# Routing weights of the last five expert pairs: spread over partitions by DMA instead of by matmul

## The edit

The weights of pairs 0, 1 and 2 are still spread by matmuls. For pairs 3 to 7 VectorE puts four more copies of the 16 weights of each token beside the first ones in comb_hl, so that the four transposes give rows 32 to 95 of ps_route as four copies of each expert's weights. ScalarE copies partitions 32 to 127 to comb_rows in SBUF in two steps, and ten DMAs of 128 KB (SBUF to SBUF) read the four copies of an expert's row and write 64 partitions with it, 16 from each copy. SyncE's queue issues the first expert of each pair, ScalarE's the second, between its other operations. VectorE then multiplies weights * up, and that by silu, which ScalarE now writes in place into the gate's bank. Gate banks are 1, 6, 1, 6, 1, 5, 6, 1, where 1 and 6 alternated before; pair 2 gets its weights after pair 3; five selection matmuls are gone.

```diff
--- before.py
+++ after.py
@@ -16,6 +16,9 @@
 SHARED = PAIRS
 CHUNKS = PAIRS + 1
 LAST = PAIRS - 1
+SELECTED = 3
+H_ORDER = {0: 1, 1: 2, 3: 3, 2: 4, 4: 5, 5: 6, 6: 7}
+ROWS = 2 * E
 REPEAT = OWN // (2 * TILES)
 CHUNK_W = 2 * P
 GU = PAIRS * CHUNK_W + 2 * H
@@ -134,9 +137,11 @@
         comb = sb("comb", [P, TILES, E])
         comb_hl = sb("comb_hl", [P, TILES, P], f32r)
         comb_t = sb("comb_t", [P, OWN], f32r)
-
-
-        silu = [sb(f"silu{c}", [P, OWN]) for c in range(CHUNKS)]
+        comb_rows = sb("comb_rows", [P, OWN])
+        comb_b = {c: sb(f"comb_b{c}", [P, OWN]) for c in range(SELECTED, PAIRS)}
+
+
+        silu = [sb(f"silu{c}", [P, OWN]) if c < SELECTED or c == SHARED else None for c in range(CHUNKS)]
         prod = [sb(f"prod{c}", [P, OWN]) for c in range(PAIRS)]
         hfull = [sb(f"hfull{c}", [P, OWN]) for c in range(CHUNKS)]
         h_hi = [sb(f"h_hi{c}", [P, OWN], f32r) for c in range(PAIRS)]
@@ -156,7 +161,7 @@
 
         ps_y = [bank[0], bank[2]]
         ps_shared = bank[4]
-        ps_gate = [bank[1], bank[6]]
+        ps_gate = [bank[1], bank[6], bank[1], bank[6], bank[1], bank[5], bank[6], bank[1]]
         ps_up = [bank[7], bank[3]]
         ps_route = bank[5]
         ps_comb = bank[4:6]
@@ -169,10 +174,11 @@
             stats2_dve stats2_joint stats2_set rstd2_set norm2_dve norm2_set half_inv_set xf_set xft_ps xft_hi_set xft_lo_set
             gw_dve gw_n2_set gw_inv_set gw_diag_set gwt_ps gwt_dve gwt_set select_set
             gu_hi_set gu_lo_set dn_hi_set dn_lo_set select_zero comb_zero
-            logit_ps half_dve half_logit_set tanh_set route_dve comb_set comb_ps comb_t_set
+            logit_ps half_dve half_logit_set tanh_set route_dve comb_set comb_ps comb_t_set comb_rows_set
             gate_ready up_ready silu_set prod_set comb_ready hfull_set shared_ps silu_shared_set shared_set shared_hi_set h_hi_set
             h_lo_pool h_lo_last shared_lo_set y_ready result_act result_dve stored""".split()
         s = {n: ctx.enter_context(nc.semaphore(n)) for n in names}
+        spread_in = {c: ctx.enter_context(nc.semaphore(f"spread_in{c}")) for c in range(SELECTED, PAIRS)}
         x_loaded = [ctx.enter_context(nc.semaphore(f"x_loaded{k}")) for k in range(PIECES)]
 
         block = ctx.enter_context(nc.Block())
@@ -188,6 +194,9 @@
 
         def tile(t):
             return slice(t * P, (t + 1) * P)
+
+        def rows_of(e):
+            return comb_rows[ROWS + e:ROWS + e + 3 * E + 1:E, :].unsqueeze(1).broadcast_to([4, H // 4, OWN])
 
         def part(k):
 
@@ -204,6 +213,9 @@
             sp.dma_start(dn[:], down_w).then_inc(s["dn_in"], 16)
             sp.wait_ge(s["select_zero"], 1)
             sp.dma_start(select_f[0:2 * E, :], pair_select).then_inc(s["select_in"], 16)
+            sp.wait_ge(s["comb_rows_set"], 2)
+            for c in range(SELECTED, PAIRS):
+                sp.dma_start(comb_b[c][0:H, :], rows_of(2 * c)).then_inc(spread_in[c], 16)
             sp.wait_ge(s["result_dve"], 1)
             sp.dma_start(out[:, piece(1)], result_t[:, piece(1)]).then_inc(s["stored"], 16)
             sp.wait_ge(s["stored"], 32)
@@ -269,10 +281,11 @@
 
             def silu_of(c):
                 act.wait_ge(s["gate_ready"], c + 1)
-                nc.scalar.activation(silu[c][:], ps_gate[c % 2][:], ACT.Silu).then_inc(s["silu_set"], 1)
+                to = silu[c] if c < SELECTED else ps_gate[c]
+                nc.scalar.activation(to[:], ps_gate[c][:], ACT.Silu).then_inc(s["silu_set"], 1)
 
             def high_of(c):
-                act.wait_ge(s["hfull_set"], c + 1)
+                act.wait_ge(s["hfull_set"], H_ORDER[c])
                 nc.scalar.copy(h_hi[c][:], hfull[c][:]).then_inc(s["h_hi_set"], 1)
 
             act.wait_ge(s["half_logit_set"], 1)
@@ -284,11 +297,19 @@
             silu_of(2)
             silu_of(3)
             act.wait_ge(s["comb_ps"], 1)
+            for end in (64, P):
+                nc.scalar.copy(comb_rows[end // 2:end, :], ps_route[end // 2:end, :]).then_inc(s["comb_rows_set"], 1)
+            act.wait_ge(s["comb_rows_set"], 2)
+            act.dma_start(comb_b[3][H:P, :], rows_of(7)).then_inc(spread_in[3], 16)
             nc.scalar.copy(comb_t[:], ps_route[:]).then_inc(s["comb_t_set"], 1)
+            act.dma_start(comb_b[4][H:P, :], rows_of(9)).then_inc(spread_in[4], 16)
             act.wait_ge(s["shared_set"], 1)
             nc.scalar.copy(h_shared[0:H, :], hfull[SHARED][0:H, :]).then_inc(s["shared_hi_set"], 1)
+            act.dma_start(comb_b[5][H:P, :], rows_of(11)).then_inc(spread_in[5], 16)
             high_of(0)
+            act.dma_start(comb_b[6][H:P, :], rows_of(13)).then_inc(spread_in[6], 16)
             silu_of(4)
+            act.dma_start(comb_b[7][H:P, :], rows_of(15)).then_inc(spread_in[7], 16)
             high_of(1)
             for c in range(5, LAST):
                 silu_of(c)
@@ -577,6 +598,16 @@
                 nc.vector.tensor_tensor(hfull[c][:], prod[c][:], ps_comb[c % 2][:], ALU.mult).then_inc(s["hfull_set"], 1)
 
 
+            def weighted_up(c):
+                dve.wait_ge(s["up_ready"], c + 1)
+                dve.wait_ge(spread_in[c], 32)
+                nc.vector.tensor_tensor(prod[c][:], comb_b[c][:], ps_up[c % 2][:], ALU.mult).then_inc(s["prod_set"], 1)
+
+            def closed(c):
+                dve.wait_ge(s["prod_set"], c + 1)
+                dve.wait_ge(s["silu_set"], c + 1)
+                nc.vector.tensor_tensor(hfull[c][:], prod[c][:], ps_gate[c][:], ALU.mult).then_inc(s["hfull_set"], 1)
+
             def shared_product():
                 dve.wait_ge(s["silu_shared_set"], 1)
                 nc.vector.tensor_tensor(hfull[SHARED][0:H, :], silu[SHARED][0:H, :], ps_shared[H:P, :],
@@ -615,27 +646,28 @@
             nc.vector.tensor_tensor(comb[:], chosen[:], scale, ALU.mult).then_inc(s["route_dve"], 1)
             dve.wait_ge(s["route_dve"], 6)
             nc.vector.tensor_tensor(comb_hl[:, :, E:2 * E], comb[:], word(comb_hl[:, :, 0:E]),
-                                    ALU.subtract).then_inc(s["comb_set"], 1)
+                                    ALU.subtract)
+            copies = word(comb_hl[:, :, ROWS:ROWS + 4 * E]).rearrange("p t (k e) -> p t k e", k=4)
+            nc.vector.tensor_copy(copies, comb[:].unsqueeze(2).broadcast_to([P, TILES, 4, E])).then_inc(s["comb_set"], 1)
             product(0)
             shared_product()
             product(1)
             product(2)
             share(0)
             share(1)
-            for c in range(3, LAST):
-                product(c)
-                share(c - 1)
-            share(LAST - 1)
-
+            weighted_up(3)
+            closed(3)
+            share(2)
+            for c in range(4, LAST):
+                weighted_up(c)
+                closed(c)
+
+            weighted_up(LAST)
+            dve.wait_ge(s["prod_set"], PAIRS)
             dve.wait_ge(s["silu_set"], PAIRS)
-            dve.wait_ge(s["comb_ready"], PAIRS)
-            nc.vector.tensor_tensor(prod[LAST][:], silu[LAST][:], ps_comb[LAST % 2][:],
-                                    ALU.mult).then_inc(s["prod_set"], 1)
-            dve.wait_ge(s["up_ready"], PAIRS)
-            dve.wait_ge(s["prod_set"], PAIRS)
             for p in range(2):
                 nc.vector.tensor_tensor(hfull[LAST][:, piece(p)], prod[LAST][:, piece(p)],
-                                        ps_up[LAST % 2][:, piece(p)], ALU.mult).then_inc(s["hfull_set"], 1)
+                                        ps_gate[LAST][:, piece(p)], ALU.mult).then_inc(s["hfull_set"], 1)
             for p in range(2):
                 dve.wait_ge(s["h_hi_set"], PAIRS + p)
                 nc.vector.tensor_tensor(h_lo[LAST][:, piece(p)], hfull[LAST][:, piece(p)],
@@ -788,9 +820,11 @@
             def gate_of(c):
 
                 pe.wait_ge(s["gu_lo_set"], c + 1 if c < 5 else c + 2)
-                if c >= 2:
+                if 2 <= c < 5:
                     pe.wait_ge(s["silu_set"], c - 1)
-                split_product(ps_gate[c % 2][:], c * CHUNK_W).then_inc(s["gate_ready"], 1)
+                elif c >= 5:
+                    pe.wait_ge(s["hfull_set"], {5: 2, 6: H_ORDER[3], 7: H_ORDER[4]}[c])
+                split_product(ps_gate[c][:], c * CHUNK_W).then_inc(s["gate_ready"], 1)
 
             def up_of(c):
                 if c >= 2:
@@ -866,20 +900,15 @@
             select_of(2)
             up_of(4)
             gate_of(5)
-            select_of(3)
             up_of(5)
             down_of(SHARED)
             down_of(0)
             gate_of(6)
-            select_of(4)
             up_of(6)
-            select_of(5)
             down_of(1)
             gate_of(7)
-            select_of(6)
             down_of(2)
             down_of(3)
-            select_of(7)
             up_of(7)
             down_of(4)
             down_of(5)
```

## What the kernel has to compute

```python
logits = _l2norm(xf) @ _l2norm(gate_w).T
scores = jax.nn.sigmoid(logits)
topk_scores, topk_idx = jax.lax.top_k(scores, K)
topk_w = topk_scores / jnp.sum(topk_scores, axis=-1, keepdims=True)
combine = jnp.sum(jax.nn.one_hot(topk_idx, E, dtype=xf.dtype) * topk_w[..., None], axis=1)
g = jnp.einsum('nd,edh->neh', xf, w_gate)
u = jnp.einsum('nd,edh->neh', xf, w_up)
y = jnp.einsum('neh,ehd->ned', jax.nn.silu(g) * u, w_down)
routed = jnp.einsum('ned,ne->nd', y, combine)
shared = jax.nn.silu(xf @ sw_gate) * (xf @ sw_up) @ sw_down
return (routed + shared).reshape(b, l, d)
```

## The kernel as it stood

| what | value |
|---|---|
| time, median of 3 (lowest to highest) | 48.77 us (48.52 to 51.07) |
| the profiled execution: its own time, its span | 48.74 us, 46.9 us |
| TensorE busy | 40.5 us (86%) |
| VectorE busy | 31.7 us (67%) |
| GpSimd busy | 27.4 us (58%) |
| ScalarE busy | 22.8 us (49%) |
| granted TensorE clock of the eight cores | 0.99 to 1.00 |
| 30 to 42 us: TensorE, GpSimd, VectorE, ScalarE busy | 12.00, 11.76, 8.01, 6.24 us |
| store of 128 KB at the end, from issue to landing | 2.0 us |

### Its profile

One profiled execution on the slowest core, in us unless ns is written; L12 is line 12 of the kernel. 1 busy time (PEld: TensorE's weight loads), 2 busy tenths in 40 slices (PEclk: granted clock), 3 DMA queues, 4 the chain that ended last, 5 costly groups with the idle time before them and its releaser, 6 DMA issues.

```text
span 46.9 us, 754 instructions; the slowest of 8 cores (46.1 to 46.9 us)
## 1 busy us (share of the span) xinstructions
PE 40.5 (86%) x232; PEld 30.4 (65%) x232; DVE 31.7 (67%) x120; ACT 22.8 (49%) x45; POOL 27.4 (58%) x36
## 2 busy tenths in 40 slices
PE   0999907799998979996999999999999999999500
PEld 0333304479954667493999878868898889899300
DVE  2206798659349999999716999899960975386300
ACT  0075088644307999403306849549712949233200
POOL 4950649201999072092490039999999999990000
PEclk9999999999999999999999999999999999999999
DMA  0489999975000000000000000000000000000060
GB/s 0 93 255 146 235 298 236 304 284 213 11 0 0 0 0 0 7 0 0 14 0 0 0 0 0 0 0 0 0 0 0 0 0 0 14 0 0 0 216 7
DMA packets 1667, 2.74 MB, mean 58 GB/s; under 512 B 336, under 2 KB 1248, under 8 KB 1664
## 3 DMA queue, kind: packets, MB, share of 16 engines
q1 hardware_dynamic: 1056, 2.29, 17.7%
q10 hardware_dynamic: 608, 0.40, 2.8%
HBM read 2.44 MB, written 0.26 MB: 57 GB/s over the span
## 4 chain that ended last, share of the span: by engine, by line
PE 60%; DVE 20%; DMA 7%; ACT 3%; issue 3%; POOL 2%; POOLq 0%
PE bank L764 9%; PE bank L760 9%; PE bank L761 8%; DMA xin<-x 7%; PE bank L670 5%; PE bank L833 4%; PE bank L807 4%; PE bank L829 4%; PE bank L830 4%; PE bank L676 4%; DVE bn L378 3%; DVE xf L524 3%; DVE att L507 2%; DVE gw_diag L467 2%; PE bank L665 2%
## 5 line engine op out<-in xcount | busy, mean ns | idle before, releaser
L654 PE MATMUL bank<-warm 128*128 128x512 bf16 x32 | 9.8, 440 | 1.1 <-DVE warm L372 1.1
L366 POOL TENSOR_TENSOR h_lo<-hfull,h_hi 128x512 fp32r<-128x512 f32 x7 | 8.8, 1296 | 0.1
L760 PE MATMUL bank<-xft_hi,gu_hi 128*128 128x512 f32 (+1 forms) x20 | 7.4, 373 | 0.0
L761 PE MATMUL bank<-xft_hi,gu_lo 128*128 128x512 f32 (+1 forms) x20 | 7.1, 361 | 0.0
L334 POOL TENSOR_TENSOR gu_lo<-gu,gu_hi 128x256 fp32r<-128x256 f32 (+1 forms) x9 | 6.1, 697 | 1.5 <-ACT gu_hi L259 1.4
L764 PE MATMUL bank<-xft_lo,gu_hi 128*128 128x512 f32 (+1 forms) x20 | 7.0, 365 | 0.0
L654 PEld LDWEIGHTS bank<-warm 128*128 128x128 bf16 x32 | 3.5, 115 | 4.6 <-issue 2.2
L272 ACT ACTIVATE silu<-bank 128x512 f32<-128x512 f32 x8 | 4.8, 595 | 3.1 <-PE bank L764 3.0
L577 DVE TENSOR_TENSOR hfull<-prod,bank 128x512 f32<-128x512 f32 x7 | 4.7, 682 | 2.2 <-PE bank L807 2.2
L276 ACT CAST h_hi<-hfull 128x512 fp32r<-128x512 f32 x7 | 4.2, 618 | 2.0 <-DVE hfull L577 1.9
L572 DVE TENSOR_TENSOR prod<-silu,bank 128x512 f32<-128x512 f32 x7 | 4.8, 685 | 0.1
(11 more groups left out here) (123 smaller groups left out, 81.5 us busy)
## 6 DMA issues: line engine op xcount, KB each, us to landing
gu<-gate_up SPq DMA_DIRECT2D x1, 576.0 KB, 8.3
dn<-down_w SPq DMA_DIRECT2D x1, 576.0 KB, 9.3
gu<-gate_up SPq DMA_DIRECT2D x1, 512.0 KB, 7.2
xin<-x ACTq DMA_DIRECT2D x2, 128.0 KB, 4.1
xin<-x SPq DMA_DIRECT2D x2, 128.0 KB, 4.0
select_f<-pair_select SPq DMA_DIRECT2D x1, 128.0 KB, 9.2
out_t<-result_t ACTq DMA_DIRECT2D x1, 128.0 KB, 2.0
out_t<-result_t SPq DMA_DIRECT2D x1, 128.0 KB, 2.0
```

The source lines that it names most:

```text
L366: nc.gpsimd.tensor_tensor(h_lo[c][:], hfull[c][:], word(h_hi[c][:]), ALU.subtract).then_inc(s["h_lo_pool"], 1)
L654: mm(bank[free][:], warm[:], warm[:].unsqueeze(1).broadcast_to([P, TILES, P]), start=True, stop=True)
L760: mm(out_[:, tokens], gu_hi[:, cols], xft_hi[:, tokens], start=True, stop=False)
L761: mm(out_[:, tokens], gu_lo[:, cols], xft_hi[:, tokens], start=False, stop=False)
```

## Timing with the edit

Change in run time: +10.3%.

The changed kernel takes 53.76 us (53.54 to 53.82) against 48.77: a ratio of 1.103, 95% interval 1.098 to 1.108. That is 10% slower, 5.0 us where 0.75 was forecast. The profiled execution took 53.54 us, with a span of 51.8 where 46.9 stood before. The 51.07 us of the kernel before was an execution in the chip's slower state and is left out of the ratio. From 30 to 42 us TensorE is busy for 9.65 us (12.00 before), GpSimd for 9.50 (11.76), VectorE for 6.03 (8.58; the 8.01 in the table of the kernel before is not what the trace has) and ScalarE for 5.81 (6.24).

A forecast was written before the change was run, and what follows sets the result against it. TensorE's chain from 30 us was taken to bound the kernel, held by GpSimd's run: h_lo[6] ends near 43.6, plus 1.19 us of matmuls, about 0.8 us later than before. Forecast 49.5 us, 0.75 above 48.77, range 48.8 to 50.3.

The forecast's parts named there:

- the transfers were taken to be off the path: Ten weight DMAs: first pair issued about 30.1 us, 2.0 us to land, wanted by VectorE near 33; later ones have more room.
- GpSimd's chain takes the saving back: GpSimd's seven back-to-back h_lo subtractions, 33.51 to 42.32 us, leave at most about 0.5 of 1.17 us usable on TensorE.
- GpSimd's h_shared at 30.61 us: Start of GpSimd's L358, said to follow ScalarE's h_shared copy; forecast to come 1.2 to 1.6 us later.
- The start at 42.88 us: TensorE's last low product of pair 6, by the chain; it bounds the usable saving at about 0.5 us.
- 43.6 + 1.19: End of h_lo[6] plus the matmuls left behind it: TensorE ends near 44.85 us instead of 44.07, 0.8 later.
- the issues on ScalarE: DMA issues between ScalarE's copies: about 0.45 us for one ahead of h_shared, a second that may overlap a copy.
- The strongest way to the other side: If ScalarE's issues and half copies cost little, GpSimd slips only 0.4 us: even or 0.2 us ahead, 48.6 us; faster 0.06.

## Afterwards

### Why the prediction was wrong

**The main cause.** The ten transfers of the weights together move only about 100 GB/s and set the pace of the last five pairs. Without them the kernel took 49.43 us, with them 53.76: they are 4.3 of the 5.0 us. Their data arrive 2.6 us per pair, VectorE waits for all five pairs (5.4 us in all), and its last pair starts 4.8 us later than before. With all ten issued by SyncE's queue the time stayed (53.94 us), so neither the second queue nor ScalarE's time for issuing is the cause. With eight copies of the weights to read from in place of four, the rate rose to 140 to 179 GB/s and the time fell to 51.74 us.

**Why they are this slow.** The rate follows the shape of the source, in two ways. One is the place that is read: one row read 64 times gave 27 GB/s at first although 16 engines were occupied, and four neighbouring rows 26 at first with four engines, where four rows 16 apart gave 92 in the same stretch, also with four. The other is the number of engines. In the changed kernel a share of 0.26 of 16 engines is four engines with no time left, or 25 GB/s for each, and the fastest loads of the same run, 346 GB/s on 16 engines, are 22 for each. By an estimate from these runs the two limits stand at about the same height here: four separate places at 27 GB/s give 108, four engines at 22 to 25 give 88 to 100. Eight copies doubled both at once, and reached 18 to 22 GB/s for each place and each engine. Which of the two holds the changed kernel back was not separated: no kernel here read many separate places with few engines.

Two pages of the Trainium skill bear on this. "DMA: Bandwidth & Descriptors", in the section on why a DMA increments its semaphore by 16, says that the engines of a transfer are the largest number up to 16 that divides the slowest dimension larger than one of both access patterns. The trace agrees with that rule: 4 x 16 x 512 into 64 rows had a share of 0.26, 8 x 8 x 512 one of 0.51, 1 x 64 x 512 one of 0.87 to 0.90. "SBUF — State Buffer", in the section on the DMA port swizzle, says that a group of four adjacent partitions shares a port and that a port gives about 27 GB/s. The runs here agree with 27 GB/s for one row and 26 for four adjacent ones, each at the start of the transfers.

**The step that failed: the transfers were taken to be off the path.** The prediction took 2.0 us from issue to landing for a transfer of 128 KB, from the store of the output, and concluded that the weights of pair 3, issued near 30.1 us, would be there before VectorE wanted them near 33, with more room for later ones. That row was of a store out of 128 partitions, with at most one other under way. The new transfers read four partitions each, and ten of them are queued together. Pair 3 was used at 34.9 us, 4.8 after its issue, and each later pair 2.6 us on average after the one before, where VectorE needs 1.4 us for a pair. A rate was needed in the sum, 1.3 MB at 100 GB/s or 13 us, and only a latency was in it; the transfers stood in the sum at nothing. With both, the first pair comes out right: 2.0 us and 256 KB at 100 GB/s give 4.6, an estimate from these rows. The range (48.8 to 50.3 us) left the case out.

**Right in kind: GpSimd's chain takes the saving back.** The prediction said that of the 1.17 us of removed selection matmuls at most about 0.5 could be used, since GpSimd's seven subtractions run back to back and end only that far ahead of their use, and that ScalarE's row copies and issues set that run later, for an end at 49.5 us. With the transfers and their issues alone left out, the kernel took 49.43 us, and the chain that ended last ran through the row copies, comb_t and GpSimd's run, which ended at 43.08 us instead of 42.32. With the row copies left out too it took 48.82, the same as before (ratio 1.002, 0.998 to 1.005): nothing of the matmuls showed, because TensorE then waits for GpSimd. In the changed kernel itself this path lies hidden behind the transfers. The close 49.5 is in part luck: it contained issues on ScalarE, which the kernel of 49.43 us does not have, and forecast GpSimd's run to end near 43.6.

**Three readings in that step.** GpSimd's h_shared at 30.61 us was said to start from ScalarE's copy; that copy had ended at 29.96, and GpSimd was busy with dn_lo until 30.53. So 0.6 us of any delay of ScalarE is free, and the row copies of 1.19 us made GpSimd only 0.76 us late. The start at 42.88 us was called the last low product of pair 6; it is the first of its two, which is the one that counts, so the 0.5 us stand. And 43.6 + 1.19 is 44.8, not 44.85, which changes nothing.

**Mis-sized: the issues on ScalarE.** The prediction took 0.45 us for one, from the first microseconds. The first one here took 1.10 us and the others 0.54 to 1.76. TensorE waited 1.8 us for comb_t instead of the 1.1 forecast, and GpSimd started its h_shared 2.1 us later instead of 1.2 to 1.6. With four copies this cost nothing, as moving all issues to SyncE left the time at 53.94 us. With eight copies, where the transfers hardly hold anybody, the same move took the kernel from 51.74 to 50.11 us.

**The strongest way to the other side** in the prediction, a start of GpSimd only 0.4 us later and 48.6 us, did not happen; even with no row copies and no transfers the kernel only came even.

### What to carry to other kernels

Cost a transfer by its rate as well as its latency, and look first at what it reads: a row spread over many partitions by DMA reads few places, and here none of them gave more than some 27 GB/s at the start, with four engines at work or with 16. Replacing matmuls of 0.23 us by 256 KB of transfers each was a bad trade in every form tried here: the best, with eight copies and all issues on SyncE, took 50.11 us beside 48.72. Before taking work from the busiest engine, look at which other engine runs back to back beside it and how far ahead of its use it ends: that distance, not the work removed, is the most that can be gained. And when an engine is to start later, look at what it was busy with before it started: that tells how much of the delay is free.

### What the hardware showed that I had not expected

- DMA engines can all be occupied and move little: share 0.87 to 0.90 at 27 GB/s. A high DMA share is no evidence of bandwidth; share and GB/s have to be read together.
- Where the copies lie matters as much as how many there are: four rows 16 apart gave 92 GB/s between 32 and 34 us, four neighbouring ones 26.
- The time of a DMA issue went with how slow the transfers queued ahead were: 0.45 us at the start, up to 1.76 in the changed kernel, up to 9.6 us with one source row. An engine that issues between its own operations stands still as long.
- With eight copies and both queues, TensorE was busy for only 0.11 us from 30 to 32 on one core and 0.13 on another of the same run; the first then ran at 0.50 of the full clock from 34 to 36 us, the second at 1.00. The same wait doesn't always bring the clock down.
